# Cross-attention and fp4 feed-forward: queries turned on the chip, maxima from on-chip high halves, feed-forward products in plain fp32

**Profiler page.** The page is one execution under the profiler, slowest core; times in us unless marked ns, Lnnn a source line. Parts: engine busy times, 40 slices in busy tenths (PEclk is TensorE's granted clock), DMA queues, the critical chain, the costliest instruction groups (busy, mean ns, idle before and its releaser), DMA issues.

```text
span 142.0 us, 2766 instructions; the slowest of 8 cores (134.7 to 142.0 us)
## 1 busy us (share of the span) xinstructions
PE 102.6 (72%) x1021; PEld 77.7 (55%) x1021; DVE 95.5 (67%) x208; ACT 73.0 (51%) x145; POOL 70.8 (50%) x85
## 2 busy tenths in 40 slices
PE   0002367500797279999999799999998997798992
PEld 0001122100354248778777377677997887797781
DVE  2516689950697016573649998818899989999921
ACT  3046349294085034554434889795683456644310
POOL 3032972993049980009408301200977868999500
PEclk9999999999999999999999999999999999999999
DMA  2999687889268992348103000000000000000110
GB/s 67 260 317 332 206 245 175 185 188 197 78 153 126 192 239 85 136 125 162 24 0 123 0 5 0 1 5 0 5 2 5 0 0 5 0 5 7 30 49 29
DMA packets 11999, 13.35 MB, mean 94 GB/s; under 512 B 4104, under 2 KB 10448, under 8 KB 11984
## 3 DMA queue, kind: packets, MB, share of 16 engines
q1 hardware_dynamic: 11984, 13.14, 37.2%
HBM read 10.40 MB, written 2.71 MB: 92 GB/s over the span
## 4 chain that ended last, share of the span: by engine, by line
PE 33%; DMA 24%; DVE 16%; issue 8%; SPq 6%; POOL 5%; ACT 5%; ACTq 0%; POOLq 0%
DMA key_stack<-key_rows 10%; DMA key_t<-in_keys_t 7%; PE psum L1136 6%; PE psum L1230 5%; PE psum L1128 5%; PE psum L1199 5%; DMA query_rows<-q_lo 4%; DMA key_rows<-k_lo 4%; PE psum L1076 3%; DVE w_raw L808 3%; PE psum L1105 3%; DVE w_g L814 3%; SPq L249 2%; PE psum L1084 2%; DVE neg_max L759 2%
## 5 line engine op out<-in xcount | busy, mean ns | idle before, releaser
L759 DVE TENSOR_REDUCE neg_max<-psum 100x1 f32<-100x361 f32 x64 | 30.5, 521 | 19.6 <-PE psum L1199 18.0
L546 ACT ACTIVATE probs<-psum 128x400 f32<-128x400 f32 (+1 forms) x48 | 22.7, 505 | 17.5 <-PE psum L1230 17.1
L1199 PE MATMUL psum<-key_stack,query_stack 96*100 96x361 f16 x48 | 19.6, 457 | 10.5 <-DMA key_stack<-key_rows 9.7
L1230 PE MATMUL psum<-query_stack,key_stack 97*128 97x200 f16 (+1 forms) x96 | 18.1, 301 | 0.9 <-ACT probs L546 0.4
L418 POOL TENSOR_TENSOR w_part_hi<-w_g,w_top 128x1536 fp32r<-128x1536 f32 (+1 forms) x3 | 8.2, 2738 | 18.6 <-DVE w_g L802 18.6
L1199 PEld LDWEIGHTS psum<-key_stack,query_stack 96*100 96x100 f16 x48 | 7.5, 166 | 15.0 <-DMA key_stack<-key_rows 10.4
L1128 PE MATMUL psum<-probs,val_ones 128*17 128x100 f32 (+1 forms) x384 | 12.5, 280 | 3.5 <-issue 3.5
L1230 PEld LDWEIGHTS psum<-query_stack,key_stack 97*128 97x128 f16 (+1 forms) x96 | 10.7, 130 | 6.2 <-issue 2.1
L1128 PEld LDWEIGHTS psum<-probs,val_ones 128*17 128x17 f32 (+1 forms) x384 | 9.3, 108 | 5.4 <-issue 4.4
L1204 PE MATMUL psum<-k_hi,q_hi 32*100 32x361 f16 x16 | 7.1, 527 | 6.3 <-issue 4.5
L1136 PE MATMUL psum<-wgu_hi,x_hi 128*100 128x352 f32 x32 | 10.9, 340 | 0.0
(11 more groups left out here) (106 smaller groups left out, 263.2 us busy)
## 6 DMA issues: line engine op xcount, KB each, us to landing
key_stack<-key_rows SPq DMA_DIRECT2D x12, 180.5 KB, 5.1
val_ones<-in_values SPq DMA_DIRECT2D x4, 408.0 KB, 5.7
key_t<-in_keys_t SPq DMA_DIRECT2D x4, 361.0 KB, 9.5
query_stack<-query_rows SPq DMA_DIRECT2D x12, 100.0 KB, 4.0
w_raw<-in_w_gate SPq DMA_DIRECT2D x1, 768.0 KB, 9.6
w_raw<-in_w_up SPq DMA_DIRECT2D x1, 768.0 KB, 11.3
key_rows<-k_hi SPq DMA_DIRECT2D x4, 180.5 KB, 5.2
key_rows<-k_lo SPq DMA_DIRECT2D x4, 180.5 KB, 5.8
```

The costliest lines, as they stand in the source:

```text
L546: nc.scalar.activation(probs[kt][0:rows, j, :, :].rearrange("p g q -> p (g q)"), psum[0:rows, SCORE + n % 2, 0:GS * S], ACT.Exp).then_inc( ...
L759: nc.vector.tensor_reduce(neg_max[b % 2][:, h:h + 1], psum[0:S, MAXB + (H * b + h) % MAX_BANKS, 0:L], AX.X, ALU.max, negate=True).then_inc ...
L1199: last = nc.tensor.matmul(dst, query_stack[0:SPLIT_ROWS, b % STACKS, a, c, :], key_stack[0:SPLIT_ROWS, b % STACKS, a, :], start=True, stop ...
L1230: last = nc.tensor.matmul(dst, key_stack[0:used, b % STACKS, a, n0:n0 + rows], query_stack[0:used, b % STACKS, a, :, :].rearrange("p c q - ...
```

**Starting point.**

- time, median of 3 runs: 145.03 us (143.76 to 146.86)
- profiled execution, its span on the slowest core: 142.0 us (cores: 134.7 to 142.0)
- PE busy: 102.6 us (72%), 1021 instructions
- PE weight loads: 77.7 us (55%)
- DVE busy: 95.5 us (67%), 208 instructions
- ACT busy: 73.0 us (51%)
- POOL busy: 70.8 us (50%)
- DMA: 13.35 MB, 11999 packets, mean 94 GB/s
- chain that ended last: PE 33%, DMA 24%, DVE 16%, issue 8%, SPq 6%, POOL 5%, ACT 5%

**Reference program.**

```python
# x (32,100,256), ctx (32,361,256), mask (32,1,100,361): all zeros in these inputs
q = layernorm(x)                                   # 16 heads of 16 channels
scores = einsum('bhqd,bhkd->bhqk', heads(q), heads(ctx)) + mask
att = einsum('bhqk,bhkd->bhqd', softmax(scores), heads(ctx))
x = x + relu(merge(att) @ wo_w.T + wo_b)
# fp4_linear quantizes BOTH operands in blocks of 16 along the last dim:
#   scale = max(max|block| / 6, 1e-12); value = nearest of 0,.5,1,1.5,2,3,4,6; times sign and scale
g, u = fp4_linear(n, w_gate), fp4_linear(n, w_up)  # n = layernorm(x), 256 -> 704
x = x + fp4_linear(silu(g) * u, w_down)            # 704 -> 256
```

**Patch.**

- Keys still go through HBM to be stacked, queries no more: they are laid out on the queries' side (`queries`, 97 columns a head) and turned by 16 fp16 transposes an item into `q_stack`. All four items have their own key stack.
- Every maximum is made from the high halves alone (`q_high_t`, `k_hi`), which stay on the chip. The mask is added by DVE in the instruction that takes the maximum, so the maxima of item 0 stand before the flag is read; only the scores depend on it. 36 products of a constant tile stand at the very beginning of PE's program.
- Attention is normalised in the layout of the queries: turned, scaled, turned back; the projection takes two products and one for the bias.
- The feed-forward's operands are plain fp32, neither split nor turned twice. The rounding of the gate and up weights moves from GpSimd and ScalarE to DVE.
- The layernorm in front of the feed-forward is not scaled before quantization; its factor goes into the blocks' scales.
- All engines' orders, the order of the DMAs and some PSUM banks differ.

```diff
 @@ SyncE
-            load_x(); load_mask(); load_weight(0); stack_ones(); load_keys(0); load_keys(1); load_weight(1) ...
+            load_x()
+            load_keys(0)
+            load_mask()
...
+            load_weight(2)
+            stack_keys(0, 0)
+            spill_keys(1, 0)
+            stack_keys(0, 1)
+            stack_max(0)
 @@ GpSimd
-            def w_round(i):
-                nc.gpsimd.tensor_tensor(w_raw[i][:, :], w_raw[i][:, :], w_g[i][:, :], ALU.add)
-            def w_parts(i, k):
-                nc.gpsimd.tensor_tensor(by_block(w_part[k][:, 0:w_n[i]]), by_block(w_g[i][:, :]), per_block((w_top, w_low)[k][i][:, :], P, w_n[i]), ALU.mult)
+            def low_queries(b):
+                for c in range(2):
+                    nc.gpsimd.tensor_tensor(in_stack(b % 2, LOW, c), q_norm[:, b, :]..., in_stack(b % 2, 0, c), ALU.subtract)
+            def w_dequantize(i):
+                nc.gpsimd.tensor_tensor(by_block(w_raw[i][:, :]), by_block(w_g[i][:, :]), per_block(w_scale[i][:, :], P, w_n[i]), ALU.mult)
 @@ ScalarE
+            def high_pairs(b):
+                for c, dst in enumerate(in_pairs(b % 2)):
+                    nc.scalar.activation(dst, src[:, :, c, :], ACT.Identity, bias=q_shift[:, b:b + 1], scale=q_rstd[:, b:b + 1])
+            def copy_stack(b, half):
+                act.wait_ge(s["stack_turned"], 2 * b + half + 1)
+                nc.scalar.copy(dst.rearrange("p h q -> p (h q)"), stack_turn).then_inc(s["stack_copied"], 1)
 @@ DVE
+                for tile in (*q_pairs, *queries):
+                    nc.vector.memset(tile[:, :, :], 0.0).then_inc(s["zeroed"], 1)
             def read_max(b, h):
-                nc.vector.tensor_reduce(neg_max[b % 2][:, h:h + 1], psum[0:S, MAXB + (H * b + h) % MAX_BANKS, 0:L], AX.X, ALU.max,
-                                        negate=True).then_inc(s["max_read"], 1)
+                nc.vector.tensor_tensor_reduce(sifted[i][:, :], psum[0:S, MAXB + i, 0:L], mask_t[:, b, :], 1.0, LOWEST,
+                                               ALU.add, ALU.max, maxima_of[b][:, h:h + 1]).then_inc(s["max_read"], 1)
             def w_round(i):
-                nc.vector.tensor_tensor(w_raw[i][:, :], w_raw[i][:, :], w_g[i][:, :], ALU.add)
+                nc.vector.scalar_tensor_tensor(w_raw[i][:, :], w_g[i][:, :], LEAST, w_raw[i][:, :], ALU.max, ALU.add)
-            def f_shifts(b): ...
-            def low_x(b): ...
-            def low_h(u): ...
 @@ PE
+            def warm(n):
+                for _ in range(n):
+                    nc.tensor.matmul(psum[:, SCORE, 0:256], blank[:, 0:P], blank[:, 0:256], start=True, stop=True)
+            def turn_stack(b, half):
+                for n in range(PAIRS):
+                    last = nc.tensor.transpose(stack_turn[:, n * S:(n + 1) * S], queries[b % 2][:, PAIRS * half + n, :], ident16[0:S, 0:S])
+            def turn_att(b, after): ...   # 4 transposes
+            def turn_out(b, after): ...   # 2 transposes
             def max_scores(b, h):
-                    if b:
-                        last = nc.tensor.matmul(dst, query_stack[0:SPLIT_ROWS, b % STACKS, a, c, :], key_stack[0:SPLIT_ROWS, b % STACKS, a, :],
-                                                start=True, stop=not masked)
-                    else:
-                        last = nc.tensor.matmul(dst, q_hi[0][rows, half, c, :], k_hi[0][rows, half, :], start=True, stop=not masked)
+                nc.tensor.matmul(dst, q_high_t[b % 2][rows, 2 * k + c, :], k_hi[b][rows, k, :], start=True, stop=True).then_inc(s["max_ready"], 1)
             def gate_up(u):
-                    split_product(dst[u % len(SETS)], lambda l, k: x_t[b % slots["x"]][l][:, k, :], lambda r, k: wgu[r][:, k, cols],
-                                  range(HALVES)).then_inc(s[done], 1)
+                    for k in range(HALVES):
+                        last = nc.tensor.matmul(dst[u % len(SETS)], x_t[b % slots["x"]][:, k, :], wgu[:, k, cols], start=(k == 0), stop=(k == HALVES - 1))
...
+                turn_max(0)
+                for h in range(0, 3):
+                    max_scores(1, h)
...
+                for h in range(0, 7):
+                    max_scores(2, h)
+                for n in range(0, 2):
+                    scores(0, n)
...
+            warm(36)
+            turn_high(0)
+            for h in range(0, 3):
+                max_scores(0, h)
...
```

More of the change, by code:

```diff
@@ L66, with xattn_ffn @@
 MAX_BANKS = 3
-def xattn_ffn(nc, x, keys_t, values, mask, wo_t_in, w_gate, w_up, w_down, key_rows, query_rows, out):
+def xattn_ffn(nc, x, keys_t, values, mask, wo_t_in, bias_in, w_gate, w_up, w_down, key_rows, out):
     stack = ExitStack()
@@ L103, in xattn_ffn @@
         q_norm = sb("q_norm", [S, B, D])
[L104 to L114, removed]
+        q_pairs = [sb(f"q_pairs{i}", [S, 2, D], F16) for i in range(2)]
+        queries = [sb(f"queries{i}", [S, H, ROWS], F16) for i in range(2)]
+        q_high_t = [sb(f"q_high_t{i}", [P, GS, S], F16) for i in range(2)]
+        q_stack = [sb(f"q_stack{i}", [ROWS, H, S], F16) for i in range(2)]
+        maxima_t = [sb(f"maxima_t{b}", [H, S], F16) for b in range(B)]
+        maxima_of = [sb(f"maxima{b}", [S, H]) for b in range(B)]
+        probs = [sb(f"probs{kt}", [P, GS, JS, S]) for kt in range(KT)]
+        att_raw = [sb(f"att_raw{i}", [P, GS, S]) for i in range(2)]
+        att_rec = [sb(f"att_rec{i}", [S, H]) for i in range(2)]
+        att = [sb(f"att{i}", [S, D]) for i in range(2)]
+        att_t = [sb(f"att_t{i}", [P, HALVES, S]) for i in range(2)]
+        wo_t = sb("wo_t", [P, HALVES, D])
+        bias = sb("bias", [1, D])
         w_n = [t * n for t, n in W_TILES]
@@ L438, in _ @@
             constants()
-            q_deviations()
+            q_deviation(0)
+            low_keys(0)
+            q_deviation(1)
+            low_queries(0)
+            q_deviation(2)
+            q_deviation(3)
+            low_queries(1)
+            low_keys(1)
+            low_queries(2)
+            low_keys(2)
+            low_queries(3)
             w_scales(0)
-            low_keys(0)
-            low_keys(1)
+            w_scales(1)
             w_ratio(0)
-            w_scales(1)
+            w_scales(2)
@@ new lines, in high_queries @@
+            def high_queries(b):
+                act.wait_ge(x_loaded[b], 16)
+                act.wait_ge(s["q_shift"], b + 1)
+                if b < 2:
+                    act.wait_ge(s["zeroed"], 4)
+                else:
+                    act.wait_ge(s["stack_turned"], 2 * (b - 1))
+                src = x_in[:, b, :].rearrange("s (a c n) -> s a c n", c=2, n=DH)
+                for c in range(2):
+                    dst = queries[b % 2][:, c::2, 0:LOW].rearrange("s a (t n) -> s a t n", t=2)[:, :, :, DH * c:DH * (c + 1)]
+                    nc.scalar.activation(dst, src[:, :, c, :].unsqueeze(2).broadcast_to([S, PAIRS, 2, DH]), ACT.Identity,
+                                         bias=q_shift[:, b:b + 1], scale=q_rstd[:, b:b + 1]).then_inc(s["q_high"], 1)
@@ L567, in w_copy @@
                 act.wait_ge(s["w_turned"], TURN0[i] + n + 1)
-                nc.scalar.copy(dst, turn_bank(rows, sum(c for _, c in srcs))).then_inc(s["w_copied"], 1)
+                nc.scalar.copy(dst, psum[0:rows, TURN, 0:sum(c for _, c in srcs)]).then_inc(s["w_copied"], 1)
             def magic(k, b):
@@ L600, in _ @@
+            constants()
+            negative_identity()
+            high_keys(0)
+            high_pairs(0)
+            normalize_queries(0)
+            high_queries(0)
+            copy_high(0)
+            normalize_queries(1)
+            high_queries(1)
+            copy_stack(0, 0)
+            high_pairs(1)
+            copy_stack(0, 1)
             sum_mask()
-            normalize_queries(0)
-            high_keys(0)
-            high_queries(0)
-            normalize_queries(1)
+            copy_stack(1, 0)
@@ L675, in _ @@
-            normalize_x(1)
-            for n in range(2, 6):
-                exponentials(3, n)
-            turned_max(3)
-            for n in range(6, 9):
-                exponentials(3, n)
-            magic("x", 1)
+            exponentials(2, 3)
+            copy_out(1)
+            for n in range(4, 9):
+                exponentials(2, n)
+            center_x(1)
+            for n in range(9, 11):
+                exponentials(2, n)
+            copy_x(0)
+            exponentials(2, 11)
@@ L682, in _ @@
+            exponentials(3, 0)
+            w_copy(1, 2)
+            exponentials(3, 1)
+            copy_att(2)
+            exponentials(3, 2)
+            magic("x", 1)
+            exponentials(3, 3)
+            w_copy(1, 3)
+            for n in range(4, 9):
+                exponentials(3, n)
+            copy_out(2)
             for n in range(9, 12):
@@ L880, in _ @@
             query_moments(3)
-            q_shifts()
+            for h in range(0, 12):
+                read_max(0, h)
             flag_mask()
-            w_maxima(0)
```

(259 more changed lines are left out.)

1205 lines of the change are left out of this document (446 added, 759 removed).

**Predicted.** The prediction took the keys' and queries' path through HBM to bound the first half, PE and DVE together the second. Giving back 16 us of DVE's wait made 145.0 - 16 = 129 us, 8 in 10 between 120 and 141.

**After the run.** The edit cost 5.8% of the run time.

| | before | after |
|---|---|---|
| time, median | 145.91 us (143.76 to 148.73, 5 runs) | 153.74 us (152.40 to 160.53, 5 runs) |
| ratio | | 1.058, 95% interval 1.043 to 1.073 |
| profiled span, slowest core | 142.0 us | 150.6 us |
| PE busy | 102.6 us | 128.8 us |
| DVE busy | 95.5 us | 89.8 us |

The account below looks back on a forecast made before the run.

Parts of the forecast that it names:

- can start at about 12 us and follow each other at DVE's pace: Maxima stage: high halves never leave the chip, so the first product avoids the HBM path; 16 us given back.
- 16 of the 18.0 us: Maxima stage: the part of DVE's 18.0 us wait for PE that the forecast gave back.
- The sum: Whole kernel: 145.0 - 16 = 129 us, with DVE's other changes cancelling within 5 us.
- The prices that the forecast used for PE: PE's second half: twelve split products 1.93 us, eight half-passes of plain fp32 over 256 columns 1.73 us.
- A gate-and-up group: PE's second half: four plain fp32 products over 352 columns take about 2.4 us, some 4 us more over the eight.
- fewer weight turns and copies: PE's second half: half of the weight turns and ScalarE's copies go, so it stays near its old size.
- A maximum with the mask: DVE, 361 columns from PSUM: estimated 0.55 to 0.60 us in place of 521 ns, 2 to 5 us over 64.
- to stay the same within 5: DVE's own sum: removed shifts, low halves and smaller work cancel the added mask, weight roundings and clears within 5 us.
- The strongest way to the other side: Masked maximum near 1 us: 64 cost DVE 27 us more, DVE bounds throughout, about 155 us; slower by over 2% 0.08.

**Why the prediction was wrong.**

The forecast was 129 us and faster; the kernel took 153.7 us and was slower by 5.8%.

- **The main cause: the redesign makes all maxima from 32-row products, and with them PE stays at half speed, 1.2 GHz, through the dense middle of the kernel.** From 11 to 96 us the granted clock is 0.50 on the slowest core, and from 50 to 80 us PE is busy for 29.4 of 30 us. The kernel before made 48 of its 64 maxima over 96 rows, and its attention groups had come to full speed (0.81 us in place of 1.47) by 74 us. With the changed kernel's maxima over 128 rows, columns, count and order kept, it took 138.24 us, 0.962 of the kernel before and not 1.058. With the kernel before's 48 maxima over 32 rows it took 153.71 in place of 144.65 us. The swap moves the time by some 14 us one way and 9 the other. The rows do not change the product itself: four in a row took 1.90 us at half speed over 32 rows and over 128.
- **The step that failed: that the 64 maxima "can start at about 12 us and follow each other at DVE's pace", which was to give back 16 of the 18.0 us that DVE waited for PE.** It took PE to be free in the first half. DVE's whole wait in front of the maxima was 19.6 us before and 12.0 after, so 7.6 us came back; with 128 rows it was 3.6, so 16.0 did. The first products did start early, at 10.3 us, from 30 to 40 us DVE was nearly full, and the first attention group started 5.4 us earlier than before (43.36 for 48.77). Then PE at half speed became the bound, and the gain was gone before the feed-forward, which began 3.2 us later than before.
- **A wait given back is not time given back.** The sum took the 16 us of DVE's wait off the kernel's time one for one. With 128 rows all 16 came back and the kernel gained 6.4 us (144.65 to 138.24): on seven of eight cores the clock fell once more in the middle, and the tail had grown to 49.4 us on the slowest core, from 42.5.
- **What the rows of before had to say.** Their clock column reads 1.00 throughout, and the forecast never asked about the clock. But the chain of waits had the same 32 products at 1.47 us around 60 us and at 0.81 us at 91 us. PE ran at half speed in the old kernel until about 73 us, hidden in part while PE waited for HBM; the change took that wait away and laid it bare. The prices that the forecast used for PE (1.93 and 1.73 us) were all read behind 97 us, at full speed.
- **The tail: mechanism right, sum wrong.** A gate-and-up group was put at about 2.4 us and took 2.37, where the split one took 1.93; the down groups, 1.30 against 1.06 for nine fp32r products, were left out. The sum then set the dearer groups against fewer weight turns and copies and entered nothing for the tail. It grew from 42.5 to 48.0 us. With each fp32 product as three fp32r ones it took 43.4 us, and the whole kernel 149.75. With 128-row maxima as well, the same edit was worth 2.5 us by the medians (138.24 to 135.75) and 3.8 by the lowest times.
- **About right: DVE.** A maximum with the mask was put at 0.55 to 0.60 us in place of 0.52. Its record is 0.53 us long, with 0.08 us of reading that overlaps the next maximum; from one start to the next it is 0.46 us, and was about 0.43. DVE's busy time went from 95.5 to 89.8 us, where it was to stay the same within 5. The strongest way to the other side, a maximum near 1 us, named 155 us; that the kernel took 153.7 is chance, as the reason did not happen.
- **The redesign itself gains time once its maxima fill the rows.** It then took 138.24 us, and 135.75 with the fp32r products as well. Both are tests and no finished kernels: over 128 rows a maximum is that of a sum over four pairs of heads, and the fp32r products leave out the operands' low parts. No run came to 129 us. The single cores whose attention groups kept full speed from about 45 us on took 131.1 us, and 125.6 with the fp32r products, so the forecast lies near what a core takes with the clock up. As it had left the clock out altogether, that nearness is no merit of its working.

Left open: what brings the clock down again in the middle (from about 70 to 82 us with 128 rows; at 60 us where one block of 36 constant products had raised it ahead of the dense stage), and why two constant products over 128 rows in front of each maximum did not hold it. So the two swaps show that the rows of these products matter, and not by what rule.

**What to carry to other kernels.**

Before PE is called free in a stage, compare one group of products that recurs through the kernel, early and late: if the same work takes 1.47 us and later 0.81, the early stage is at half clock, whatever the clock column says, and taking away a wait there can find PE as the next bound. Here a product with fewer rows at the same columns saved PE nothing and cost it its clock; try the same kernel with the rows filled before building an order around it. A plain fp32 product is dearer on PE than three fp32r products of the same shape (2.37 against 1.93 us a group), so splitting can pay where PE ends the tail; the instructions that make the low parts were left out of this test and have to be counted against it.

**What the runs showed of the hardware that was not expected.**

- PE was busy for 10.00 of 10 us from 50 to 60 us, and again from 70 to 80 us, at a granted clock of 0.50, and no group of attention products ran at full speed before 91 us on any core. In this kernel the rows that the maxima's products use made the difference, in both directions: 153.74 to 138.24 us with 128 for 32 rows, and 144.65 to 153.71 us with 32 for 96. The Trainium skill, page TensorE: Matmul & The Clock Gate, section What's actually happening, has the gate follow how busy PE has been; these rows, with PE busy throughout at 0.50, do not agree, and the measurement decides.
- Products of constant zeros are no sure remedy, though they use all 128 rows. A block of 36 over 256 columns raised the clock for some 17 us; two of 361 columns before each of 39 maxima did not hold it, and cost 22 us (176.34 against 153.74 us, medians on different chips), since a maximum then took PE 0.72 us at full speed and 1.24 at half, beside DVE's 0.46.
- Adding the mask in the instruction that takes the maximum cost DVE next to nothing: 0.46 us from one start to the next over 361 columns, where the plain maximum took about 0.43.
